# Holding the shared-expert products until POOL's last scatter, and thinning the waits of the first gathers

## The chip, the core and the metric

One core of a Trainium2 chip runs the whole kernel. Its engines are named as in the profile: PE (TensorE), DVE (VectorE), ACT (ScalarE), POOL (GpSimd) and SP (SyncE, which here only starts DMAs). A name with a q behind it (POOLq, DVEq) is the engine's sequencer, which handles branches and waits and hands instructions to the engine. The metric is the device time of one execution in microseconds: 130.19 us is the median of three runs before the change (129.76 to 130.26).

## The reference: what is computed

The input x has 4 x 512 tokens of 128 features. First comes a dilated attention block, x + layernorm(attention(layernorm(x))), which the change does not touch. Then a mixture of experts on the normed tokens h (2048 rows of 128):

```
logits = h @ gate_w                       # 16 experts
top 2 of softmax(logits) + gate_b, weights are the logits of the two
per expert: the (at most 320) assigned tokens with the largest weight
    y[token] += weight * (silu(h @ w1) * (h @ w3)) @ w2
shared: mean over 2 shared experts of (silu(h @ sw1) * (h @ sw3)) @ sw2, for all tokens
x + layernorm(y + shared)
```

With the drawn inputs only 5 of the 16 experts get tokens, so each loop over experts runs five times.

## The kernel before

The kernel keeps all tokens in SBUF and writes the order of work of each engine out by hand; engines meet at semaphores only.

**Middle of the kernel.** DVE works out, expert by expert, which token sits in which of the 320 slots (`tokens`, and for the first expert `first_position` and `first_index`, lines 1042 to 1080). POOL then gathers those rows of h from a table in HBM by indirect DMAs (`gather`, `gather_pair`, `gather_rows`, lines 527 to 550), two tiles of 128 rows per expert and one tile shared by a pair of experts: 13 gathers. Four buffers (AHEAD = 4) are filled ahead. PE, ACT and DVE run the expert (`expert` of each engine), and POOL scatters the results into a table ytab in HBM by 13 indirect DMAs (`scatter`, lines 558 to 573). In POOL's own order the first five experts' gathers all stand before the first scatter.

**Waits of a gather.** For buffers that are used a second time a gather waits until the former rows were transposed (s_gt) and the former destinations computed (s_dst), then for the table of h to be in HBM (s_hw, 64), then for its own token indices (s_tok0 or s_tok). For the first four experts the values asked of s_gt and s_dst are at most 4, and SP adds START = 4 to both counters in the first microseconds, so these waits never last. [...] 

**Loops over experts.** The number n of experts in use is known only on the chip. `places` (line 342) writes all 16 bodies out, each inside an If of the one before (line 346), so an engine that finds n <= j jumps once, over all the bodies that are left, to the code behind the loop.

**Shared experts.** The hidden layers of the shared experts are computed on PE and ACT earlier, in the gaps of the routing. What remains is 16 products on DVE, gu = gu * upc, each 128 x 512 f32 from two SBUF operands (`product`, line 1093). Four (IN_SECOND) run inside the body of expert 1; the other twelve follow DVE's loop over experts (line 1133). PE's second matmuls of the shared experts (`down`, line 1289) take the products in order: each product feeds 8 of the profile's 128 matmuls, and PE's order is downs for products 0 to 12, `sums(0)`, products 13 and 14, `sums(1)`, product 15, `sums(2)`, `sums(3)`.

**The end.** SP and ACT wait until all scatters have landed (`scattered`, line 393) and load ytab back as eight DMAs (line 403), a first and a second choice for each of four groups of tokens. DVE adds the two choices of a group (`add_choices`, line 1149), PE adds that into the shared sum (`sums`, line 1443), DVE takes mean and variance (`end_stats`, lines 749 to 757), POOL the inverse root (line 474), ACT or DVE the norm and the residual, and SP and ACT store. DVE's order there is add 0, add 1, statistics of group 0, add 2, add 3, statistics of groups 1, 2 and 3.

Of the kernel before, what the change touches and what calls it, by code (L numbers as in the profile page):

```python
# [41 lines left out]
AHEAD = 4  # L42
# [5 lines left out]
START = 4  # L48
# [44 lines left out]
def build(nc, x, gate_w, gate_b, ew1, ew3, ew2, sw1, sw3, sw2, consts, out):  # L93
# [5 lines left out]
    with ctx:  # L99
# [3 lines left out]
        def sem(name):  # L103
            return ctx.enter_context(nc.semaphore(name))
# [176 lines left out]
        s_zero, s_pad, s_hw = sem("zeros_set"), sem("pad_row_written"), sem("htab_written")  # L281
# [28 lines left out]
        s_dst = sem("destinations_ready")  # L310
        s_lone = sem("last_third_tile_scattered")
        s_gt, s_gtc = sem("gathered_transposed"), sem("gathered_T_copied")
# [3 lines left out]
        s_yl = [sem(f"y{g}_loaded") for g in range(B)]  # L316
        s_y3 = sem("choices_added")
        s_n = sem("number_of_experts_ready")
        s_warm = sem("zero_rows_gathered")
        s_sum = sem("result_summed")  # L320
        s_n4, s_fin, s_out = sem("result_normed"), sem("result_ready"), sem("out_written")
# [20 lines left out]
        def places(eng, n, body):  # L342

            def from_(j):

                with eng.If(n > j):
                    body(j, j % AHEAD)
                    if j + 1 < E:
                        from_(j + 1)

            body(0, 0), body(1, 1)
            from_(2)
# [65 lines left out]
        def in_use(eng):  # L418

            return eng.value_load(elist_i[0:1, E:E + 1], min_val=2, max_val=E)  # L420
# [42 lines left out]
        def _(pool):  # L463
# [5 lines left out]
            def normalise(k, b, shifted):  # L469

                q = group(b)
                seen = 2 * b
                pool.wait_ge(s_var[k], b + 1)
                g_.tensor_tensor(rstd[k][:, q], var[k][:, q], half[:], ALU.pow).then_inc(s_r[k], 1)  # L474
                if shifted:
                    pool.wait_ge(s_r[k], seen + 1)
                    g_.tensor_tensor(shift[k][:, q], nmean[k][:, q], rstd[k][:, q], ALU.mult).then_inc(s_r[k], 1)  # L477
# [44 lines left out]
            pool.wait_ge(s_n, 1)  # L522
            n = in_use(pool)

            last_token, last_result = pool.to_reg(N), pool.to_reg(2 * N - 1)

            def gather_rows(rows_at, place, counted):
                g_.indirect_dma_start(  # L528
                    out=xg[:, place, :], out_offset=None, in_=htab[:, :],
                    in_offset=bass.IndirectOffsetOnAxis(ap=rows_at, axis=0),  # L530
                    bounds_check=last_token, oob_is_err=False).then_inc(s_gat[counted], 16)

            def gather(j, k):
                pool.wait_ge(s_gt, j + 1 - AHEAD + START)
                pool.wait_ge(s_dst, j + 1 - AHEAD + START)
                pool.wait_ge(s_hw, 64)
                for m in range(2):
                    pool.wait_ge((s_tok0, s_tok)[m], j + 1 + START)
                    gather_rows(tok[:, 3 * j + m:3 * j + m + 1], 3 * k + m, k)

            def gather_pair(j, k):
                if j == 0:
                    pool.wait_ge(s_tok, 2 + START)
                else:
                    with pool.If(n > j + 1):
                        pool.wait_ge(s_tok, j + 2 + START)
                pool.wait_ge(s_gt, j + 2 - AHEAD + START)
                pool.wait_ge(s_dst, j + 2 - AHEAD + START)
                pool.wait_ge(s_hw, 64)
                gather_rows(tok[:, 3 * j + 2:3 * j + 3], 3 * k + 2, k)  # L550

            def scatter_rows(rows, place, signal):
# [21 lines left out]


            gather(0, 0), gather_pair(0, 0), gather(1, 1)
            with pool.If(n > 2):
                gather(2, 2), gather_pair(2, 2)
            with pool.If(n > 3):
                gather(3, 3)  # L580
            with pool.If(n > AHEAD):
                gather(AHEAD, 0), gather_pair(AHEAD, 0)
# [7 lines left out]
                            gather_pair(j + AHEAD + 1, (k + 1) % AHEAD)  # L590

            places(pool, n, scatter_and_gather)
            for b in range(B):
                normalise(3, b, True)

# [127 lines left out]
        def _(dv):  # L723
# [368 lines left out]
            def product(at):  # L1092
                v.tensor_tensor(gu[:, at, :], gu[:, at, :], upc[:, at, :], ALU.mult).then_inc(s_gu, 1)  # L1093
# [36 lines left out]

            places(dv, n, expert)

            for at in range(IN_SECOND, 4 * SU):
                product(at)

# [343 lines left out]
```

## Time and profile before

| what | value |
|---|---|
| median of three runs | 130.19 us |
| the profiled execution, its own time | 129.08 us |
| its span, first to last instruction | 127.2 us |
| mean granted TensorE clock | 0.986 |
| busy PE, DVE, ACT, POOL | 112.4, 97.5, 61.7, 58.7 us |
| 13 gathers on POOL (L528) | 13.5 us, mean 1036 ns |
| 13 scatters on POOL (L553) | 14.2 us, mean 1095 ns |
| 16 products on DVE (L1093) | 9.8 us, mean 685 ns |

The busy times add up over stages that have different limits, so the order of the stages is read from the timeline: attention to about 28 us, gate and routing to 70 us, gathers, experts and scatters from 70 to 107 us, load-back and final norm after that.

### The profile page before, as it was taken

What the parts mean: (1) busy time and instruction counts of PE and PEld (TensorE: products, weight loads), DVE (VectorE), ACT (ScalarE), POOL (GpSimd) and SP (SyncE); (2) the same over time, 40 slices, a digit from 0 to 9 for tenths busy, and PEclk for the clock granted to TensorE, in tenths of its full rate; (3) what the DMA queues carried; (4) which work ended last, traced back from release to release, by engine and by line L of the source; (5) the groups of instructions that cost most, each with busy time, mean ns of one, the idle gap of its engine ahead of it and who ended that gap; (6) DMA issues with size and microseconds to landing.
All of it is one profiled execution on the core that took longest, in us unless ns stands there. A gap on an engine that the chain in (4) does not pass through costs nothing.

```text
span 127.2 us, 2801 instructions
## 1 busy us (share of the span) xinstructions
PE 112.4 (88%) x851; PEld 87.0 (68%) x855; DVE 97.5 (77%) x476; ACT 61.7 (48%) x170; POOL 58.7 (46%) x82
## 2 busy tenths in 40 slices
PE   6988999999999998999899799999999699999300
PEld 2438885786887776787675557876876599999200
DVE  4797698896699999989899867779453399068982
ACT  2187368567269942335442524455444200681671
POOL 2283144665997410000000687787777882005670
PEclk9999999999999999999999999999999999999995
DMA  3991000000079380000000387455311100792036
GB/s 115 315 358 31 0 0 0 5 0 3 0 253 362 137 268 9 5 0 0 8 0 0 104 215 216 137 142 79 76 41 55 61 11 3 232 327 106 0 122 208
DMA packets 9894, 12.73 MB, mean 100 GB/s; under 512 B 1548, under 2 KB 7310, under 8 KB 9874
## 3 DMA queue, kind: packets, MB, share of 16 engines
q1 hardware_dynamic: 6962, 7.02, 17.4%
q0 software_dynamic: 1504, 3.71, 10.5%
q10 hardware_dynamic: 1408, 1.77, 3.9%
q8 instruction: 8, 0.13, 0.4%
q14 instruction: 12, 0.10, 0.3%
HBM read 7.60 MB, written 5.05 MB: 99 GB/s over the span
## 4 chain that ended last, share of the span: by engine, by line
PE 39%; DVE 22%; DMA 13%; issue 8%; ACT 7%; POOL 6%; ACTq 1%; DVEq 1%; POOLq 0%
DMA y<-ytab 6%; PE bank L1175 6%; DMA ytab<-ye,dst 5%; ACT xn L602 5%; PE bank L1248 5%; PE bank L1253 5%; POOL ytab L553 4%; PE bank L1198 3%; PE bank L1268 3%; PE bank L1207 3%; DMA x_in<-in_L_attn_x 2%; PE bank L1411 2%; PE bank L1222 2%; DVE reached L923 2%; DVE pick L884 2%
## 5 line engine op out<-in xcount | busy, mean ns | idle before, releaser
L474 POOL TENSOR_TENSOR rstd<-var,half 128x4 f32<-128x4 f32 x16 | 17.0, 1060 | 27.7 <-DVE var L757 19.0
L528 POOL DMA_INDIRECT xg<-htab,tok x13 | 13.5, 1036 | 29.0 <-DVE tok L1069 25.1
L658 ACT ACTIVATE gu<-bank 128x256 f32<-128x256 f32 x32 | 13.8, 442 | 18.7 <-PE bank L1253 18.7
L1248 PE MATMUL bank<-hT,w1s 128*128 128x256 f32 x64 | 20.2, 397 | 0.0
L1253 PE MATMUL bank<-hT,w3s 128*128 128x256 f32 x64 | 19.7, 390 | 0.0
L1175 PE MATMUL bank<-idle 128*128 128x512 bf16 x62 | 16.4, 405 | 1.4 <-DVE idle L763 1.3
L1289 PE MATMUL bank<-w2m,gu 128*128 128x128 f32 x128 | 15.1, 277 | 1.1 <-issue 1.1
L553 POOL DMA_INDIRECT ytab<-ye,dst x13 | 14.2, 1095 | 4.0 <-issue 3.0
L1289 PEld LDWEIGHTS bank<-w2m,gu 128*128 128x128 f32 x128 | 14.6, 192 | 1.5 <-issue 1.5
L659 ACT ACTIVATE upc<-bank 128x256 f32<-128x256 f32 x32 | 13.7, 444 | 0.0
L1253 PEld LDWEIGHTS bank<-hT,w3s 128*128 128x128 f32 x64 | 11.5, 190 | 1.3
L1175 PEld LDWEIGHTS bank<-idle 128*128 128x128 bf16 x66 | 6.6, 102 | 8.2 <-issue 3.1
L1248 PEld LDWEIGHTS bank<-hT,w1s 128*128 128x128 f32 x64 | 10.9, 190 | 1.5 <-ACT upc L659 0.2
L1093 DVE TENSOR_TENSOR gu<-gu,upc 128x512 f32<-128x512 f32 x16 | 9.8, 685 | 2.5 <-issue 2.5
L709 ACT ACTIVATE x<-x,shift 128x128 f32<-128x128 f32 x16 | 4.8, 387 | 9.3 <-issue 9.3
L1123 DVE TENSOR_TENSOR gue<-sile,bank 128x320 f32<-128x320 f32 x10 | 4.8, 486 | 5.4 <-ACT sile L677 5.4
L1411 PE MATMUL bank<-w2e,gue 128*128 128x128 f32 x60 | 8.6, 285 | 0.5 <-DVE gue L1123 0.3
L1411 PEld LDWEIGHTS bank<-w2e,gue 128*128 128x128 f32 x60 | 7.3, 191 | 1.8 <-DVE gue L1123 1.7
L602 ACT ACTIVATE xn<-bank,shift,rstd 128x128 f32<-128x128 f32 x14 | 5.3, 456 | 5.0 <-POOL shift L477 5.0
L686 ACT ACTIVATE ye<-bank,wslot 128x128 f32<-128x128 f32 (+1 forms) x15 | 4.6, 361 | 6.3 <-PE bank L1411 6.3
L1401 PE MATMUL bank<-xgT,w1e 128*128 128x320 f32 x20 | 7.0, 433 | 0.0
L1402 PE MATMUL bank<-xgT,w3e 128*128 128x320 f32 x20 | 7.0, 433 | 0.0
(178 smaller groups left out, 216.8 us busy)
## 6 DMA issues: line engine op xcount, KB each, us to landing
ytab<-zeros POOLq DMA_DIRECT2D x8, 256.0 KB, 3.9
htab<-h SPq DMA_DIRECT2D x4, 264.0 KB, 2.8
y<-ytab SPq DMA_DIRECT2D x4, 256.0 KB, 5.2
y<-ytab ACTq DMA_DIRECT2D x4, 256.0 KB, 6.0
out<-x_in SPq DMA_DIRECT2D x3, 256.0 KB, 2.2
cst<-in_constants SPq DMA_DIRECT2D x1, 661.5 KB, 5.8
w1e<-in_L_ffn_ew SPq DMA_DIRECT2D x5, 128.0 KB, 2.8
w3e<-in_L_ffn_ew SPq DMA_DIRECT2D x5, 128.0 KB, 2.9
```

What stands on the lines that cost most here:

```text
L474: g_.tensor_tensor(rstd[k][:, q], var[k][:, q], half[:], ALU.pow).then_inc(s_r[k], 1)
L528: g_.indirect_dma_start(out=xg[:, place, :], out_offset=None, in_=htab[:, :], in_offset=bass.IndirectOffsetOnAxis(ap=rows_at, axis=0), bou ...
L553: g_.indirect_dma_start(out=ytab[:, :], out_offset=bass.IndirectOffsetOnAxis(ap=dst[0:rows, place:place + 1], axis=0), in_=ye[0:rows, plac ...
L602: return s_.activation(dst_, src, ACT.Identity, bias=shift[k][:, t:t + 1], scale=rstd[k][:, t:t + 1])
L658: s_.activation(gu[:, at, half_], bank[UP_BANK[u]][:, 0:256], ACT.Silu)
L659: s_.activation(upc[:, at, half_], bank[UP_BANK[u]][:, 256:512], ACT.Identity).then_inc(s_sil, 1)
L1093: v.tensor_tensor(gu[:, at, :], gu[:, at, :], upc[:, at, :], ALU.mult).then_inc(s_gu, 1)
L1175: t_.matmul(bank[bank_][:], idle[:, 0:128], idle[:], start=True, stop=True)
L1248: t_.matmul(bank[UP_BANK[u]][:, 0:256], w1s[:, k // HB, 128 * (k % HB):128 * (k % HB) + 128], hT[:, at:at + 256], start=True, stop=True)
L1253: t_.matmul(bank[UP_BANK[u]][:, 256:512], w3s[:, k // HB, 128 * (k % HB):128 * (k % HB) + 128], hT[:, at:at + 256], start=True, stop=True) ...
L1289: t_.matmul(sum_of(t), gu[:, SU * (t // 4) + k, 128 * (t % 4):128 * (t % 4) + 128], w2m[:, k, :], start=t in (0, 4, 8, 12, 14) and k == 0, ...
L1411: last = t_.matmul(bank[6][:, 128 * m:128 * m + 128], gue[:, hb, columns_of_tile(m, k)], w2e[:, k, hb, :], start=m == 0 and hb == 0, stop= ...
```

## The change

A new semaphore s_issued is raised once by POOL's sequencer, behind POOL's loop over experts. DVE waits for it between its own loop over experts and the twelve remaining products. In the gathers the wait for s_hw is made once ahead of all of them, and the waits for s_gt and s_dst are left out for the experts 0 to 3, which use a buffer for the first time.

```diff
+        s_issued = sem("last_scatter_issued")
...
+            pool.wait_ge(s_hw, 64)
             last_token, last_result = pool.to_reg(N), pool.to_reg(2 * N - 1)
...
             def gather(j, k):
-                pool.wait_ge(s_gt, j + 1 - AHEAD + START)
-                pool.wait_ge(s_dst, j + 1 - AHEAD + START)
-                pool.wait_ge(s_hw, 64)
+                if j >= AHEAD:
+                    pool.wait_ge(s_gt, j + 1 - AHEAD + START)
+                    pool.wait_ge(s_dst, j + 1 - AHEAD + START)
                 for m in range(2):
                     pool.wait_ge((s_tok0, s_tok)[m], j + 1 + START)
...
-                pool.wait_ge(s_gt, j + 2 - AHEAD + START)
-                pool.wait_ge(s_dst, j + 2 - AHEAD + START)
-                pool.wait_ge(s_hw, 64)
+                if j + 1 >= AHEAD:
+                    pool.wait_ge(s_gt, j + 2 - AHEAD + START)
+                    pool.wait_ge(s_dst, j + 2 - AHEAD + START)
                 gather_rows(tok[:, 3 * j + 2:3 * j + 3], 3 * k + 2, k)
...
             places(pool, n, scatter_and_gather)
+            pool.sem_inc(s_issued, 1)
             for b in range(B):
                 normalise(3, b, True)
...
             places(dv, n, expert)
 
+            dv.wait_ge(s_issued, 1)
             for at in range(IN_SECOND, 4 * SU):
                 product(at)
```

## Rows read from the trace of the kernel before

**Rows 1.** Chain of waits, its end: start us, us, what was waited for.

```profile
93.07 2.27 DMA ytab<-ye,dst
...
104.30 3.07 DMA ytab<-ye,dst
...
108.84 7.34 DMA y<-ytab
116.19 0.69 DVE y L1149
116.89 0.81 DVE bn L749 x4
```

**Rows 2.** Timeline of POOL and DVE alone: start us, us, instruction [idle before it].

```profile
70.16 1.02 POOL L528 DMA_INDIRECT xg<-htab,tok  x1 [25.06 <-DVE tok L1069]
...
73.06 1.11 POOL L528 DMA_INDIRECT xg<-htab,tok  x1 [0.58 <-DVE tok L1052]
...
84.89 1.00 POOL L528 DMA_INDIRECT xg<-htab,tok  x1 [0.30 <-issue]
86.19 1.36 POOL L528 DMA_INDIRECT xg<-htab,tok  x1 [0.30 <-issue]
...
99.50 0.98 POOL L553 DMA_INDIRECT ytab<-ye,dst  x1 [0.30 <-issue]
100.78 1.41 POOL L553 DMA_INDIRECT ytab<-ye,dst  x1 [0.30 <-issue]
102.50 1.50 POOL L553 DMA_INDIRECT ytab<-ye,dst  x1 [0.30 <-issue]
104.30 1.45 POOL L553 DMA_INDIRECT ytab<-ye,dst  x1 [0.30 <-issue]
...
69.19 0.15 DVE L1069 TENSOR_TENSOR tok<-tokf,bank 128x1 int32<-128x1 f32 x1
...
72.63 0.16 DVE L1052 TENSOR_TENSOR tok<-tokf,bank 64x1 int32<-64x1 f32 x1
...
85.40 2.49 DVE L1093 TENSOR_TENSOR gu<-gu,upc 128x512 f32<-128x512 f32 x4
```

**Rows 3.** Timeline of all engines, 99 to 120 us.

```profile
99.75 1.35 PE L1289 MATMUL bank<-w2m,gu 128*128 128x128 f32 x10 [0.66 <-issue]
100.64 7.32 DVE L1093 TENSOR_TENSOR gu<-gu,upc 128x512 f32<-128x512 f32 x12 [2.54 <-issue]
...
101.58 10.76 PE L1289 MATMUL bank<-w2m,gu 128*128 128x128 f32 x94 [0.47 <-issue]
...
111.43 0.69 DVE L1149 TENSOR_TENSOR y<-y 128x512 f32<-128x512 f32 x1 [3.48 <-DMA y<-ytab]
...
112.18 1.16 PE L1443 MATMUL bank<-y,cst 128*128 128x128 f32 x8
...
116.75 1.95 PE L1443 MATMUL bank<-y,cst 128*128 128x128 f32 x16
116.80 0.88 DVE L749 BATCH_NORM_STATS2 bn<-bank 128x6 f32<-128x128 f32 x4
...
118.28 0.88 DVE L749 BATCH_NORM_STATS2 bn<-bank 128x6 f32<-128x128 f32 x4
...
119.76 0.88 DVE L749 BATCH_NORM_STATS2 bn<-bank 128x6 f32<-128x128 f32 x4
```

**Rows 4.** Single lines, sequencers' part: ns min/median/max, first and last start us.

```profile
L346 DVEq COMPARE_BRANCH  x4: 50/50/56, 85.2 to 97.8; - x4
L346 ACTq COMPARE_BRANCH  x4: 34/34/50, 86.5 to 99.1; - x4
L346 POOLq COMPARE_BRANCH  x4: 40/40/50, 88.8 to 101.3; - x4
...
L396 ACTq FUSED_REGOPS  x4: 81/88/110, 99.6 to 105.4; - x4
...
L538 POOLq EVENT_SEMAPHORE  x5: 43/43/43, 69.4 to 82.1; - x5
```

## The prediction

> **What bounds the kernel now.** I read the end of the chain of waits first, then the timeline of POOL with DVE, then that of all engines behind 99 us, then the branch lines of the sequencers. The chain ends in the last scatter's DMA, the load-back of ytab, the add of the last group and the statistics [rows 1]: landing 104.30 + 3.07 = 107.37, add 3 starts at 116.19. So the date on which POOL's last scatter lands looks like what sets the end. POOL reaches that date without a pause: from the third gather at 73.06 every indirect DMA follows the one before after 0.30 us [rows 2]. An undisturbed one takes 0.98 to 1.00 us; four take 1.36 to 1.50, and these are the ones that start while the 128 x 512 products run on DVE (85.40 to 87.89, and from 100.64 on) [rows 2, 3]. The gather of 84.89 met the first product only in its last half and took 1.00, so what hurts is a product at its start.
>
> There is a second chain that the first one hides. PE works on the shared matmuls from 101.58 and has next to no gap until its last sum ends at 116.75 + 1.95 = 118.70 [rows 3]. The third and fourth groups' sums take 1.95 us together, so the third is ready at 116.75 + 0.98 = 117.73, and 0.06 later (the lag from the add's end at 111.43 + 0.69 = 112.12 to the sum at 112.18) DVE could start its statistics: 117.79. It started at 118.28. PE's slack before it sets the end is 0.49 us.
>
> **First gathers.** The first index is written at 69.19 + 0.15 = 69.34, the sequencer's separate wait for it is over at 69.4, and the gather starts at 70.16, 0.8 us after the index [rows 2, 4]. The third gather, whose token wait rides on the DMA already, starts 73.06 - 72.79 = 0.27 us after its index. So gather 1 can start at 69.34 + 0.27 = 69.61, 0.55 earlier, and gather 2 behind it. That is lost at gather 3, which needs an index that DVE writes at 72.79 whatever POOL does. From there POOL is back to back as before. Expert 0 needs gather 3 as well, so nothing behind it moves. The wait for s_hw, now made once, falls into POOL's 25.06 us of idle time. Value: 0. Bounds: -0.27, if gather 3 starts straight at its index, and 0.11, if it lengthens as it did (1.11 against 1.00).
>
> **What the hold gives.** Scatter 11 starts at 100.78 as before. With no product beside them, 11, 12 and 13 take 0.98 each with 0.30 between, so 13 starts at 103.36 and ends at 104.34, against 104.30 + 1.45 = 105.75: 1.41 us. The load-back can start 1.41 us earlier (1.74 if it lands 2.27 us after its start, as the undisturbed one of 93.07 did, and not 3.07 [rows 1]; nothing below needs more than 1.41).
>
> **When the hold ends.** This is the step on which the sign hangs. The increment belongs to POOL's sequencer. The sequencer runs ahead of the scatters: its last branch of the loop, the exit, is at 101.3, while scatter 11 runs and 12 and 13 have not started [rows 2, 4]. So the hold doesn't end with scatter 13 but when the sequencer arrives behind the loop. The trace has two such exits to compare: DVE takes its exit at 97.8 and its first product starts at 100.64, 2.84 us on, 2.54 of them idle for no reason shown [rows 3, 4]; ACT takes its exit at 99.1 and handles the first instruction behind it at 99.6, 0.5 us on [rows 4]. Counted in the built program of before, DVE jumps over some 210 instructions there, ACT over 100 and POOL over 170. POOL's jump is nearer to DVE's, so I take 2.84: the first held product starts at 101.3 + 2.84 = 104.1. Bounds: 101.8 with ACT's 0.5, and 104.45 if the increment queues behind scatter 13 (104.34 and some 0.1 to wake DVE).
>
> [...]
>
> [...]
>
> With 104.1, product 1 meets scatter 13 (103.36 to 104.34) only in its last quarter, which cost the gather of 84.89 nothing; I keep the 1.41.
>
> **What the hold costs.** Twelve products take 7.32 us as before and end at 104.1 + 7.32 = 111.4 instead of 107.96. The loads arrive at 111.43 - 1.41 = 110.0, so add 0 runs at 111.4, no later than before. DVE itself loses nothing that counts. PE does. Products 0 to 3 come from expert 1's body and feed 32 matmuls: 10 from 99.75, 22 more from 101.58. Between 101.58 and 112.18 it does 94, so 0.113 each, and the 32nd is through at 101.58 + 22 x 0.113 = 104.06. Before, product 4 was long done (100.64 + 0.69 = 101.33). Now it is done at 104.1 + 0.69 = 104.79, and PE starts again at 104.85. PE is late by 0.79 us, and stays so: it needs 8 x 0.113 = 0.90 us per product, DVE makes one in 0.61, so there is no further wait, and no gap later in which to catch up.
>
> **The sum.** The statistics of the third group can start at 117.79 + 0.79 = 118.58 on PE's side. On DVE's side they would have come earlier than 118.28. Everything behind them (statistics of the last group, root, norm, residual, store) hangs on DVE's order and keeps its distance. So the end moves by 118.58 - 118.28 = +0.30 us. In one formula, with P for the start of the first held product: the end moves by P - 103.80, but by no less than the larger of -0.49 (PE's slack) and what the scatters gain. Against the profiled execution's own 129.08 us that is 129.4. That execution was 1.11 us below the median of the runs shown; on the median 130.19 the same step gives 130.5 us.
>
> **Rivals.**
> (a) The code behind POOL's loop is at hand, as for ACT. P = 101.8. PE never waits. Scatter 11 is nearly spared (0.43 us), 12 and 13 are as slow as before. The end moves by -0.4: 129.8. For it: ACT's 0.5 us. Against it: POOL jumps over 170 instructions, ACT over 100.
> (b) The other side: the increment waits for the descriptors of scatter 13. P = 104.45, PE is late by 1.14, the end moves by +0.65: 130.8, slower. It decides as soon as P passes 103.80; each 0.1 us of later increment is 0.1 us at the end. For it: nothing in the trace shows an increment of a POOL sequencer behind an indirect DMA. Against it: waits and branches of that sequencer at 101.3 pass scatters that haven't started.
> (c) In the timed runs the load-back is later than in the profiled one, which was 1.11 us faster than their median. If all of that lies in the load-back, PE's slack there is 1.6 and not 0.49, the end moves by 0.79 - 1.6 = -0.8, and the time is 129.4. For it: the load-back is the only long DMA at the end of the chain [rows 1]. Against it: the other 100 us can hold the 1.11 as well.
> (d) The products don't slow the scatters; the last three are long for some other reason. Then the scatters gain nothing, and PE's 0.79 is paid against 0.49 of slack all the same: +0.3, as in the forecast, but with add 3 at 116.2. Against it: gather 13, too, is 1.36 beside the products of 85.40.
>
> **From cases to numbers.** The forecast (with (d), which gives the same time) 0.5, (a) 0.2, (b) 0.13, (c) 0.14, anything else 0.03. About 0.5% of this time, 0.65 us, is what can be told from no change. The forecast's own range is 129.9 to 130.9, with P uncertain by 0.3 and the runs by as much. The range reaches to (c) at 129.4 and past (b) to 131.1. Faster than 0.65: most of (c), a little of (a), 0.17. Slower: half of (b), the upper edge of the forecast, 0.15. Within: 0.68.
>
> **What would show it.** Right: gather 1 near 69.6 and gather 3 still near 73.06; scatters 11 to 13 all at 0.98, the last ending near 104.3; the first held product near 104.1 with PE idle for some 0.7 us before its 33rd matmul; the first load-back 1.4 us earlier; the end's statistics following PE's sums and not add 3. Wrong: a first product before 103.4 (then PE never waits, and the time falls), scatters 12 and 13 still at 1.4 to 1.5, or PE that catches up before 112.

## The result

The changed kernel took 128.62 us (median of 9 runs, 128.45 to 129.02), and the kernel before, on the same chip, 129.42 us (9 runs, 128.92 to 130.26). The ratio is 0.9944, with a 95% interval of 0.9921 to 0.9967: 0.72 us faster, between 0.43 and 1.02. The forecast of 130.5 us was wrong, and the time lies below its range. The profiled execution took 128.59 us, 0.49 less than the one of before. Medians here are of all runs, ratios and intervals only of runs within 1.5% of the kernel's fastest, since one kernel below has slower ones.

First POOL and DVE alone in the kernel after, to be laid beside [rows 2]:

```profile
69.76 1.02 POOL L530 DMA_INDIRECT xg<-htab,tok  x1 [24.52 <-DVE tok L1072]
...
73.20 1.11 POOL L530 DMA_INDIRECT xg<-htab,tok  x1 [1.12 <-DVE tok L1055]
...
99.64 0.98 POOL L555 DMA_INDIRECT ytab<-ye,dst  x1 [0.31 <-issue]
100.92 0.98 POOL L555 DMA_INDIRECT ytab<-ye,dst  x1 [0.30 <-issue]
102.21 1.28 POOL L555 DMA_INDIRECT ytab<-ye,dst  x1 [0.30 <-issue]
103.80 1.45 POOL L555 DMA_INDIRECT ytab<-ye,dst  x1 [0.30 <-issue]
...
101.94 7.31 DVE L1096 TENSOR_TENSOR gu<-gu,upc 128x512 f32<-128x512 f32 x12 [3.70 <-POOLq L595]
```

The first held product starts at 101.94 and not at 104.1. Scatter 11 is spared (0.98 against 1.41), scatter 12 in part (1.28 against 1.50), scatter 13 not at all. The last one ends at 103.80 + 1.45 = 105.25, against 105.75 before. The first gather is 0.4 earlier and the third is not.

The lines of the sequencers say why, as in [rows 4] (ns min/median/max, first and last start in us):

```profile
L347 POOLq COMPARE_BRANCH  x4: 40/40/50, 89.0 to 101.4; - x4
...
L595 POOLq EVENT_SEMAPHORE  x1: 17/17/17, 101.9 to 101.9; - x1
```

POOL's sequencer leaves the loop at 101.4 and signals 0.5 us later, as ACT did behind its own exit (99.1 to 99.6 [rows 4]), and not 2.8 us later, as DVE did (97.8 to 100.64 [rows 3, 4]). Scatters 12 and 13 have not started by then.

What it did to the end shows in all engines behind 99 us, as in [rows 3]:

```profile
99.90 1.35 PE L1293 MATMUL bank<-w2m,gu 128*128 128x128 f32 x10 [0.66 <-issue]
101.71 10.76 PE L1293 MATMUL bank<-w2m,gu 128*128 128x128 f32 x94 [0.46 <-issue]
...
106.42 1.76 SPq L404 DMA_DIRECT2D y<-ytab  x4
...
114.89 1.28 DVE L1153 TENSOR_TENSOR y<-y 128x512 f32<-128x512 f32 x2
...
116.78 1.95 PE L1447 MATMUL bank<-y,cst 128*128 128x128 f32 x16
...
117.87 0.89 DVE L752 BATCH_NORM_STATS2 bn<-bank 128x6 f32<-128x128 f32 x4 [0.21 <-PE bank L1447]
...
119.36 0.88 DVE L752 BATCH_NORM_STATS2 bn<-bank 128x6 f32<-128x128 f32 x4
```

PE never waits for a product: its 94 matmuls are one row of the same 10.76 us. The load-back is issued at 106.42 instead of 107.45. Only half of that 1.03 us is the scatters': the last one starts 0.50 earlier (103.80 for 104.30), and the load-back follows its start by 2.62 us instead of 3.15. Add 3 (the second of the two at 114.89) is over at 116.17, before PE starts the last sums. The third group's statistics wait for PE, and the fourth's start at 119.36 instead of 119.76, 0.40 earlier although everything from gather 3 on lies 0.14 later in this execution. The chain of waits has changed hands with it; its end has no DMA in it any more, as it had in [rows 1]:

```profile
101.71 10.76 PE bank L1293 x94
112.47 0.89 PE bank L1447 x8
113.37 1.79 PE bank L1293 x16
115.15 0.89 PE bank L1447 x8
116.05 0.89 PE bank L1293 x8
116.94 0.91 PE bank L1447 x8
...
117.87 0.90 DVE bn L752 x4
```

### The profile page after: what moved, and what is told of

Same layout as the page of the kernel before. It is cut to its first block, busy times and chain, and to the rows that moved or that the text cites. A ratio compares the mean times of both kernels' runs of the same rounds, so it can differ in the third digit from the quotient of the medians.

```text
span 126.8 us, 2794 instructions
## 1 busy us (share of the span) xinstructions
PE 112.6 (89%) x855; PEld 86.9 (69%) x855; DVE 97.6 (77%) x476; ACT 61.7 (49%) x170; POOL 58.0 (46%) x82
## 4 chain that ended last, share of the span: by engine, by line
PE 58%; DVE 26%; ACT 6%; issue 3%; DMA 3%; POOL 2%; DVEq 1%; POOLq 0%
PE bank L1293 12%; PE bank L1179 6%; PE bank L1252 5%; PE bank L1257 5%; PE bank L1415 4%; ACT xn L605 4%; PE bank L1406 3%; PE bank L1405 3%; PE bank L1202 3%; PE bank L1272 3%; PE bank L1211 3%; DMA x_in<-in_L_attn_x 3%; PE bank L1226 2%; PE bank L1447 2%; DVE reached L926 2%
## 5 line engine op out<-in xcount | busy, mean ns | idle before, releaser
L1179 PE MATMUL bank<-idle 128*128 128x512 bf16 x66 | 17.3, 406 | 1.3 <-DVE idle L766 1.3
L555 POOL DMA_INDIRECT ytab<-ye,dst x13 | 13.6, 1046 | 4.0 <-issue 3.0
```

Of the source, the lines that this page charges most:

```text
L555: g_.indirect_dma_start(out=ytab[:, :], out_offset=bass.IndirectOffsetOnAxis(ap=dst[0:rows, place:place + 1], axis=0), in_=ye[0:rows, plac ...
L1179: t_.matmul(bank[bank_][:], idle[:, 0:128], idle[:], start=True, stop=True)
```

## The experiments

My theory after the result: the hold does all of it, its end is the moment at which POOL's sequencer gets past the loop, and PE then sets the end. Rivals: the gathers' waits give the time; the length of POOL's jump had nothing to do with it; the load-back still sets the end.

**The two parts apart.** The hold alone:

```
+            pool.sem_inc(s_issued, 1)
...
+            dv.wait_ge(s_issued, 1)
```

> The kernel before with the hold alone; the waits of the first gathers as they were. Theory (the hold does it all: POOL's sequencer signals 0.49 us after its exit branch, the first held product starts about 1.3 us later than before, scatter 11 takes 0.98 us instead of 1.41, and the end is then set by PE): first held product at 101.7 to 102.0, scatter 11 at 0.98, 12 between 1.25 and 1.50, 13 at 1.45; time 0.4 to 0.8 us below before, as of the whole change. Rival (the earlier first gathers, or the waits taken out of POOL's sequence, give the time): within 0.2 us of before.

Measured 128.81 us, ratio 0.9968 (0.9942 to 0.9994): 0.4 us faster. Its first held product stands where the theory put it, and so does scatter 12:

```profile
101.84 7.31 DVE L1095 TENSOR_TENSOR gu<-gu,upc 128x512 f32<-128x512 f32 x12 [3.70 <-POOLq L594]
...
102.11 1.28 POOL L554 DMA_INDIRECT ytab<-ye,dst  x1 [0.30 <-issue]
```

The waits of the gathers alone, that is the changed kernel without those two lines:

> The changed kernel without the hold; only the waits of the first gathers are thinned. Theory: gather 1 at 69.6 to 69.8, gather 3 at 73.0 to 73.2 as before, first held product at 100.6, last scatter to 105.7; within 0.2 us of before. Rival (the gathers give the time): 0.4 to 0.8 us below before.

Measured 129.15 us, ratio 0.9993 (0.9966 to 1.0019): not told from no change. Its gathers are those of the kernel after (the first at 69.73, the third at 73.18), its scatters those of before. The intervals of the two parts overlap, so the times alone separate them only barely; the rows add that the earlier first gathers are lost at the third one. Together they put the gain down to the hold. Some rows of this execution were not expected:

```profile
102.25 10.76 PE L1290 MATMUL bank<-w2m,gu 128*128 128x128 f32 x94 [1.02 <-issue]
...
104.42 1.45 POOL L554 DMA_INDIRECT ytab<-ye,dst  x1 [0.31 <-issue]
107.04 1.76 SPq L403 DMA_DIRECT2D y<-ytab  x4
...
118.41 0.89 DVE L750 BATCH_NORM_STATS2 bn<-bank 128x6 f32<-128x128 f32 x4 [0.20 <-PE bank L1444]
```

PE's pause ahead of its eleventh shared matmul is 1.02 us here and 0.46 to 0.75 in all others that have it, and it makes the statistics wait for PE though nothing is held. The load-back follows the last scatter's start by 2.62 us, as in the kernel after, so the shorter stretch isn't shown to be the hold's. More on the pause below.

**A hold to the very end.** The signal comes from an instruction of the engine POOL, behind the last scatter:

```
-            pool.sem_inc(s_issued, 1)
+            g_.memset(h[:, 0, D + 3:D + 4], 0.0).then_inc(s_issued, 1)
```

> The changed kernel with the signal given by a one-element memset of POOL itself behind the last scatter, so that the hold ends when the descriptors are written and not when the sequencer has passed. Theory (products cost the scatters their time, and PE has no room to catch up): scatters 11 to 13 all at 0.98, the last ending near 104.4; first held product at 104.4 to 104.8; PE idle for 1.1 to 1.5 us before its 33rd matmul on the shared results; the end, by first product minus 103.80, 0.6 to 1.0 us above before. Rival A (the late scatters are long for another reason): scatters 12 and 13 at 1.3 to 1.5 all the same. Rival B (PE catches up its wait, the load-back decides): 1.2 to 1.4 us below before.

Measured 129.83 us, ratio 1.0040 (1.0016 to 1.0063): 0.5 us slower than before. The timeline shows each piece:

```profile
100.89 0.98 POOL L555 DMA_INDIRECT ytab<-ye,dst  x1 [0.30 <-issue]
...
102.18 0.98 POOL L555 DMA_INDIRECT ytab<-ye,dst  x1 [0.30 <-issue]
103.47 0.93 POOL L555 DMA_INDIRECT ytab<-ye,dst  x1 [0.30 <-issue]
104.37 0.13 POOL L595 MEMSET h<- 128x1 f32 x1
104.54 7.31 DVE L1096 TENSOR_TENSOR gu<-gu,upc 128x512 f32<-128x512 f32 x12 [6.33 <-POOL h L595]
105.29 8.30 PE L1293 MATMUL bank<-w2m,gu 128*128 128x128 f32 x72 [0.89 <-DVE gu L1096]
...
118.99 0.89 DVE L752 BATCH_NORM_STATS2 bn<-bank 128x6 f32<-128x128 f32 x4 [0.20 <-PE bank L1447]
```

All scatters are spared, the last ends at 104.40, and PE pays for it: it stands for 0.89 us ahead of its 33rd matmul and never gets it back. The third group's statistics start at 118.99, 0.71 later than before [rows 3], where P - 103.80 gives 0.74. This is the forecast's rival (b), with its place, its sign and nearly its price. Rival A (other cause of the long scatters) and rival B (PE catches up) both fall. The memset starts at 104.37, within 0.03 us of the last scatter's end and 2.5 us later than the plain increment did: here an instruction of the engine itself marks the end of the scatters' rows, and the increment doesn't. That such a row is the writing of descriptors, as the expectation has it, no row shows.

**Was it the code at hand?** The forecast would have needed 2.84 us between POOL's exit and its signal, as between DVE's exit and its first product. That a sequencer stops there for code that is not at hand was the author's guess. So I put code that is never run between the exit and the signal:

```
+            with pool.If(n > E + 1):
+                for _i in range(300):
+                    g_.memset(h[:, 0, D + 3:D + 4], 0.0)
             pool.sem_inc(s_issued, 1)
```

> The changed kernel with 300 instructions that are never run between POOL's exit from the experts and its signal, jumped over by a branch that is always taken. Theory (the prediction failed only in that POOL's code behind the loop was at hand; had the sequencer needed to fetch it, as DVE's did for 2.5 us, the forecast would have stood): signal 2 to 3 us after the exit branch, so at 103.5 to 104.3; first held product there; scatters 11 and 12 at 0.98; the end 0 to 0.6 us above before. Rival (the distance of a jump doesn't matter, DVE's 2.5 us are something of DVE): signal 0.5 to 0.7 us after the branch, as in the changed kernel, and its time within 0.2 us.

128.94 us, ratio 0.9970 (0.9946 to 0.9993), and the signal 0.49 us behind the branch. But the condition can never hold, and the trace has no branch between the exit and the signal: the 300 instructions are not in the program, so this was the changed kernel a second time and says nothing on the question. With n > E - 2, which isn't true here but could be, they stay:

> The changed kernel with 300 instructions that are never run between POOL's exit from the experts and its signal, jumped over by a branch on the number of experts that the build keeps. Theory (the prediction failed only in that POOL's code behind the loop was at hand; had the sequencer had to fetch it, as DVE's did for 2.5 us, the forecast would have stood): signal 2 to 3 us after the exit branch, at 103.5 to 104.4; first held product there; scatters 11 and 12 at 0.98; the end, by first product minus 103.80, 0 to 0.6 us above before. Rival (the distance of a jump doesn't matter, DVE's 2.5 us are something of DVE): signal 0.5 to 0.7 us after the branch, as in the changed kernel, and its time within 0.2 us.

130.61 us, ratio 1.0107 (1.0077 to 1.0137): 1.4 us slower than before, and some 2 us slower than the changed kernel. Single lines of its sequencers:

```profile
L347 POOLq COMPARE_BRANCH  x4: 40/40/50, 88.9 to 101.3; - x4
...
L595 POOLq COMPARE_BRANCH  x1: 45/45/45, 101.8 to 101.8; - x1
...
L598 POOLq EVENT_SEMAPHORE  x1: 17/17/17, 104.8 to 104.8; - x1
```

and its timeline:

```profile
104.83 7.31 DVE L1099 TENSOR_TENSOR gu<-gu,upc 128x512 f32<-128x512 f32 x12 [6.70 <-POOLq L598]
105.58 8.31 PE L1296 MATMUL bank<-w2m,gu 128*128 128x128 f32 x72 [0.97 <-DVE gu L1099]
...
119.28 0.89 DVE L755 BATCH_NORM_STATS2 bn<-bank 128x6 f32<-128x128 f32 x4 [0.20 <-PE bank L1450]
```

The loop's exit takes 0.5 us as before; the jump over the 300 instructions takes 3.0. So a stop of that length is not something of DVE alone; that DVE's 2.5 us of idle time behind its exit [rows 3] have the same cause is argued and not shown. By first product minus 103.80 the end was to move by 1.03: the third group's statistics moved by 1.00 (119.28 for 118.28), and the interval of 1.0 to 1.8 for the time just holds it. The expectation of 0 to 0.6 was too low because the signal came 3.5 us behind the loop's exit, 0.5 for the exit and 3.0 for the second jump, and not 2 to 3.

The trace of this run also has more instruction packets: queue q14, of the kind instruction, has 14 here and 12 in the changed kernel (13 in one run without the second jump), and two of these here, where the changed kernel has one, fall between 101.8 and 104.9, around the stop. That fits a wait for code; it does not show that the stop was one.

**What sets the end now?** The changed kernel with PE's sums of the third group drawn ahead of the last eight shared matmuls:

```
-            down_part(3, 3)
-            sums(2), sums(3)
+            sums(2)
+            down_part(3, 3)
+            sums(3)
```

> The changed kernel with PE's sums of the third group ahead of the last eight shared matmuls instead of behind them. Theory (PE sets the end of the changed kernel): the third group is summed 0.9 us earlier, its statistics start at 117.57 straight behind the second group's instead of at 117.87, and the last group's follow; 0.3 us below the changed kernel, 0.7 to 1.0 below before. Rival (the load-back still sets the end): no difference from the changed kernel.

128.54 us, ratio 0.9952 (0.9928 to 0.9976), 0.6 us below before and not the expected 0.7 to 1.0. That is inside what the changed kernel itself gave in its three comparisons, so the time alone doesn't settle it. The statistics do what the theory says, 117.53 for the forecast 117.57, and the last group's 0.35 earlier than after:

```profile
117.53 0.88 DVE L752 BATCH_NORM_STATS2 bn<-bank 128x6 f32<-128x128 f32 x4
...
119.01 0.89 DVE L752 BATCH_NORM_STATS2 bn<-bank 128x6 f32<-128x128 f32 x4
```

The same exchange on the kernel before:

> The kernel before with the same exchange on PE. Theory (in the kernel before the load-back and add 3 set the end, PE has 0.49 us of slack): within 0.2 us of before in an execution with PE's short pause ahead of its 11th shared matmul (0.47 us), up to 0.3 below in one with a long pause. Rival (PE sets the end already there): 0.3 us or more below before.

129.18 us, ratio 0.9976 (0.9949 to 1.0004): not told from no change. In its profile the exchange only makes PE wait for the load-back's add:

```profile
116.72 1.16 PE L1443 MATMUL bank<-y,cst 128*128 128x128 f32 x8 [0.32 <-DVE y L1149]
```

**PE's pause.** If PE sets the end, its pause ahead of the eleventh shared matmul should be worth its length. 60 matmuls that are never run, ahead of the expert loop, move PE's code:

```
+            with pe.If(n > E - 2):
+                keep_clock(2, 60)
             pe.wait_ge(s_sil, HALF_UPS - LATE_UPS)
```

> The changed kernel with 120 PE instructions that are never run ahead of the expert loop, jumped over by one branch, so that all of PE's code behind lies further on. Theory (PE sets the end, and its pause of 0.46 to 1.02 us ahead of the 11th shared matmul is a fetch of code that begins only at the loop's exit): the pause goes or moves, the shared matmuls end 0.4 to 0.7 us earlier, and the time falls by 0.3 to 0.7 us below the changed kernel. Rival A (the pause is a wait for something else): the pause stays. Rival B (another fetch then stalls PE inside the experts): slower than the changed kernel.

130.07 us, ratio 1.0013 (0.9980 to 1.0047). In the profiled execution the pause is gone, which suggests that it depends on where the code lies:

```profile
100.63 11.85 PE L1293 MATMUL bank<-w2m,gu 128*128 128x128 f32 x104 [0.81 <-issue]
```

but the time didn't fall: the runs lie between 128.82 and 131.52 us. The profiled execution took 130.99, and its load-back is issued late, at 107.57, so it says nothing about the runs near 128.9. Why these gained nothing stays open, and what the pause is worth is not shown.

**Both levers together.** Three kernels on one chip, beside the changed kernel once more:

> The changed kernel once more, beside the next ones on the same chip. Theory: 0.3 to 0.8 us below before, first held product 1.0 us after POOL's exit branch at the latest, PE without a wait from its 11th shared matmul to its last sum.

128.72 us, ratio 0.9967 (0.9941 to 0.9993), 0.4 us below before.

The changed kernel with a new order of PE's sums:

```
             downs(0), downs(1), downs(2)
-            down_part(3, 0)
             sums(0)
-            down_part(3, 1), down_part(3, 2)
-            sums(1)
-            down_part(3, 3)
-            sums(2), sums(3)
+            down_part(3, 0), down_part(3, 1)
+            sums(1), sums(2)
+            down_part(3, 2), down_part(3, 3)
+            sums(3)
```

> The changed kernel with PE's sums drawn forward: the first group's behind 96 shared matmuls instead of 104, the second's and third's together behind 112, the last 16 shared matmuls and the fourth group's sum behind them. Theory (in the changed kernel the end hangs on PE's order of work, and the load-back has room left): the first sums at 111.4, the statistics of the first group at 112.8, those of the last at 118.5 to 118.8 instead of 119.36; 0.5 to 0.9 us below the changed kernel. Rival (the load-back is already the bound): add 1 or add 3 comes last ahead of the statistics, and no more than 0.2 us is gained.

128.01 us, ratio 0.9912 (0.9879 to 0.9945): 1.1 us below before and 0.7 below the changed kernel beside it. This version beats both. PE's rows have the new order, and the last statistics start 0.43 earlier than after:

```profile
111.58 1.06 PE L1447 MATMUL bank<-y,cst 128*128 128x128 f32 x8
...
114.26 1.95 PE L1447 MATMUL bank<-y,cst 128*128 128x128 f32 x16
...
117.83 1.06 PE L1447 MATMUL bank<-y,cst 128*128 128x128 f32 x8
...
118.93 0.89 DVE L752 BATCH_NORM_STATS2 bn<-bank 128x6 f32<-128x128 f32 x4 [0.33 <-PE bank L1447]
```

It is 0.13 to 0.43 later than the expected 118.5 to 118.8, of which 0.28 is PE's pause, 0.75 us in this execution for 0.47. The same order on the kernel before:

> The kernel before with the new order of PE's sums and no hold. Theory (the load-back binds there): PE waits for the first add, statistics follow add 3; 0 to 0.3 us below before, and 0.5 us or more above the changed kernel with the same order. Rival (PE's order is worth as much without the hold): 0.5 to 0.9 us below before.

129.35 us, ratio 1.0003 (0.9983 to 1.0023): nothing. PE now waits, and the chain still runs through the load-back:

```profile
112.54 1.16 PE L1443 MATMUL bank<-y,cst 128*128 128x128 f32 x8 [0.78 <-DVE y L1149]
```

```profile
109.23 7.17 DMA y<-ytab
...
116.43 0.69 DVE y L1149
```

So the order of PE's sums is worth 0.7 us with the hold and nothing without it. So the load-back sets the end without the hold and PE with it, but for executions like that of the gathers alone, where a long pause of PE put its sums last without a hold. Last, the new order with a hold that is longer by three small activations on ACT:

```
+            ac.wait_ge(s_issued, 1)
+            for i in range(3):
+                ac.wait_ge(s_late, i) if i else None
+                s_.activation(ex[:], ..., ACT.Identity).then_inc(s_late, 1)
...
-            dv.wait_ge(s_issued, 1)
+            dv.wait_ge(s_late, 3)
```

> The same order of PE's sums, and the hold lengthened by three small activations on ACT behind POOL's signal. Theory: first held product at 103.1 to 103.6, scatter 12 at 0.98 instead of 1.28, 13 at 1.2 to 1.45; PE, whose 33rd shared matmul is due at 104.2, doesn't wait; the load-back 0.3 to 0.5 us earlier; 0 to 0.3 us below the kernel with the new order alone. Rival (PE waits): its time above that kernel's by the length of the wait.

128.03 us, ratio 0.9903 (0.9869 to 0.9937), the same as without the longer hold:

```profile
101.61 9.87 PE L1298 MATMUL bank<-w2m,gu 128*128 128x128 f32 x86 [0.47 <-issue]
...
102.13 0.99 POOL L556 DMA_INDIRECT ytab<-ye,dst  x1 [0.30 <-issue]
103.18 7.31 DVE L1101 TENSOR_TENSOR gu<-gu,upc 128x512 f32<-128x512 f32 x12 [5.05 <-ACT ex L712]
103.42 1.25 POOL L556 DMA_INDIRECT ytab<-ye,dst  x1 [0.30 <-issue]
```

The first product is 1.4 later, PE still doesn't wait, scatter 12 is spared and the last ends at 104.67. With PE at the end of the chain that buys nothing more.

## Why the prediction was wrong

- **When the hold ends: this is the step that failed.** It took DVE's 2.84 us for POOL's exit because 170 instructions are nearer to 210 than to 100. The measured value is ACT's: 0.5 us, first product 101.94, and with it PE's wait of 0.79 us fell away. In the rows the delay is either 0.5 us (jumps of about 100 and 170) or 2.5 to 3.0 (210 and 300), with nothing between, so the nearest of two rows was no estimate; no run looked for what separates the two. That it is whether the code is at hand, as rival (a) and the expectations have it, was the author's guess and is not shown. Where both ends have a row and nothing excludes either, the step was an even bet at best, and the chance of 0.2 for rival (a) was too low.
- **Rival (a) is what happened.** It had scatter 11 spared by 0.43, PE without a wait, and an end 0.4 us earlier. The profile has 0.43, no wait, and 0.40 at the last statistics. The changed program was compared three times: 0.72, 0.39 and 0.43 us, all with intervals that hold 0.4 except the first, which begins at 0.43. Scatter 12 was 0.22 better than (a) said. That both end at 0.4 is partly luck: (a) had it from what scatter 11 gains, with the load-back still last, while in the trace the scatters gain 0.50 and PE is last. Allowing for the 0.14 by which this execution runs late from gather 3 on, the last statistics come 0.54 earlier, which is about PE's slack of 0.49.
- **The cost to PE and the formula were right.** Had P been 104.1, PE would have been late: at 104.54 PE waits 0.89 us, the third group's statistics come 0.71 later and the kernel is 0.5 slower (formula 0.74); at 104.83 it waits 0.97, they come 1.00 later and the kernel is 1.4 slower (formula 1.03).
- **PE's slack of 0.49 us** was read rightly, and it is what limits the gain: the load-back is issued 1.03 us earlier, the last statistics only 0.40. That PE would then be the bound was in the formula, but not drawn out as a lever; a new order of PE's sums is worth another 0.7.
- **What the hold gives**, 0.98 for each of scatters 11 to 13, is right for a hold that covers them, and the hold as changed covered only one.
- **First gathers: right.** 69.76 for 69.61, the third gather unmoved, no time alone. In the kernel after the first index is over at 69.33 + 0.16 = 69.49, the sequencer's own wait at 69.4 (L538 of before) has no counterpart, and the gather starts 0.27 us after its index, as predicted. The counters whose waits were left out are raised by SP between 1.7 and 2.3 us (L428 of before), 67 us before the first gather.
- **The base was off as well.** The forecast was +0.30 on a median of 130.19 from three runs. In the four comparisons the kernel before had medians of 129.28 to 129.42. Those three are among the nine of the first, and the other six have a median of 129.30; against these six the changed kernel's mean is 0.58 us lower, nearer to the 0.4 of the later comparisons. Of the 1.88 us between forecast and result, 0.77 is that base (130.19 - 129.42); the other 1.1 is the step (0.30 up instead of 0.80 down). I took the higher median though the profiled 129.08 spoke for a lower one.
- Rival (c), a later load-back in the timed runs, isn't needed: its 0.8 fits the first comparison alone. Rival (d) is refuted by the spared scatters of the longer holds.

## What to carry to other kernels

In this kernel the signal of POOL's sequencer behind its loop came at 101.9, and scatters 12 and 13 started at 102.21 and 103.80: it did not say that they had run. Where a signal is to stand behind such instructions, read from the trace when it comes; here a memset of POOL gave it at 104.4, within 0.1 us of the last scatter's end on POOL. Price both dates. A wait that frees one chain is worth at most the slack of the next one; find that chain first and look at what order can do for it, because the hold and the order of PE's sums were worth 0.4 and nothing alone, and 1.1 together.

## What the runs showed of the hardware

- Beside the products a scatter or gather seems to be held up once, at its start, and not along its length. Take the time from the start of the product that is running to the scatter's end: 0.14 + 1.41 before and 0.27 + 1.28 after are both 1.55 us, a product lasts 7.31 / 12 = 0.61, and 1.55 - 0.61 = 0.94 is nearly the undisturbed 0.98. The gather of [rows 2] at 86.19 fits too: the second product starts at 85.40 + 0.61 = 86.01, and 0.18 + 1.36 = 1.54. Scatters that start within 0.03 us of a product's start come to 1.45 to 1.53. So the scatter seems to wait for the end of the running product, and products that start behind it don't slow it. This is read from the rows of several kernels; no run was made for it alone.
- A jump cost POOL's sequencer 0.5 us over about 170 instructions (101.3 to 101.8) and 3.0 us over 300 (101.8 to 104.8). Code that is never run so changed this kernel's time by some 2 us: 130.61 against 128.62 to 128.94.
- PE's pause ahead of its eleventh shared matmul took 0.46 or 0.47 us in most profiled executions, 0.74 or 0.75 in three and 1.02 in one. In a kernel whose end PE sets, this difference is of the size of the whole change. The instruction packet on queue q8 behind the loop's exit is listed at 99.8 in the execution with 1.02 us and at 99.2 and 99.3 in before and after. A wait for code is the author's guess from this; no run shows it by itself.
